# Long convolution of a fused image-and-text block: the length-708 transform done on even and odd samples apart

## The diff under test

Input rows of a block are now taken as even samples (r = 0) and odd samples (r = 1), 118 of each. For the 118 frequencies of half 0 the odd part and the even part are computed apart (two banks in place of one sum); half 0 is even + odd, half 1 is even - odd. ScalarE copies the odd part to SBUF, VectorE forms the six sums and differences per sample (`both_out`), each 118 x 512. The forward matmuls per sample go from 48 to 24. After the products of both halves VectorE forms their sums and differences (`halves`, six operations of 118 x 512), and the inverse then produces the even and the odd outputs separately: 24 matmuls of 118 columns in place of 24 of 236. The forward transform of both halves stands at the place of half 0, the inverse at the place of the second inverse. Loads and views are laid out for even and odd rows.

```diff
-                for part in range(3):
-                    n = 3 * j + part
-                    if n >= 4:
-                        pe.wait_ge(copied, 6 * i + n - 3)
+                for n in range(6):
+                    part, r = n // 2, 1 - n % 2
+                    if n == 4:
+                        pe.wait_ge(odd_out, 3 * i + 1)
+                    if n == 5:
+                        pe.wait_ge(both_out, 6 * i + 2)
...
                     for p, dst, q0, q1 in pieces:
-                        for r in range(2):
-                            for wp, xq in PARTS:
-                                o = mm(dst, dft[:, wp, r, 2 * j + p, :],
...
+                        for wp, xq in PARTS:
+                            o = mm(dst, dft[:, wp, r, p, :],
+                                   vt[:, xq, r, q0:q1, :].rearrange("p q c -> p (q c)"),
+                                   start=((wp, xq) == PARTS[0]), stop=((wp, xq) == PARTS[-1]))
                     o.then_inc(ready, 1)
...
-            def inverse(i, j):
-                if j == 0:
-                    pe.wait_ge(s.vf_done, 6 * i + 5)
-                pe.wait_ge(s.pw_done, 28 * i + 14 * j + 14)
+            def inverse(i):
                 for q in range(NQ):
+                    pe.wait_ge(s.pm_done, 6 * i + 2 * q + 2)
                     for k in range(2):
-                        for f in (2 * j, 2 * j + 1):
-                            o = mm(bk[:, q, k * BL:(k + 1) * BL], xf[j][:, f % 2, q, k * 128:(k + 1) * 128],
-                                   idft[:, f, :], start=(f == 0 and k == 0), stop=(f == 3),
-                                   skip_group_check=True)
-                    if j == 1:
-                        o.then_inc(s.y_ready, 1)
+                        for r in range(2):
+                            for c in range(2):
+                                o = mm(bk[:, q, k * BL + r * T:k * BL + (r + 1) * T],
+                                       (ta, xf1)[r][:, c, q, k * 128:(k + 1) * 128], idft[:, r, c, :],
+                                       start=(k == 0 and r == 0 and c == 0), stop=(c == 1), skip_group_check=True)
+                    o.then_inc(s.y_ready, 1)
...
                 if front:
-                    spectrum_v(i, 0)
+                    spectrum_v(i)
                 if back:
                     down(c, 2, 3)
-                    up(c, 8, 13)
-                if front:
-                    spectrum_v(i, 1)
-                if back:
-                    up(c, 13, 16)
-                if front:
-                    inverse(i, 0)
-                if back:
+                    up(c, 8, 16)
                     down(c, 3, 5)
                 if front:
-                    inverse(i, 1)
+                    inverse(i)
                     output(i)
...
+            def both_out(ready, odd_done, done, i, bank0):
+                for n in range(3):
+                    dve.wait_ge(odd_done, 3 * i + n + 1)
+                    dve.wait_ge(ready, 6 * i + 2 * n + 2)
+                    odd = vo[:, n, 0:2, :] if n < 2 else vo[:, :, 2, :]
+                    even = bk[0:T, bank0(2 * n + 1), :].rearrange("p (x c) -> p x c", x=2)
+                    for j, op in ((0, ALU.add), (1, ALU.subtract)):
+                        v.tensor_tensor(vf[:, j, n, 0:2, :] if n < 2 else vf[:, j, :, 2, :], even, odd, op
+                                        ).then_inc(done, 1)
...
+            def halves(i):
+                for q in range(NQ):
+                    v.tensor_tensor(ta[:, :, q, :], xf0[:, :, q, :], xf1[:, :, q, :], ALU.add).then_inc(s.pm_done, 1)
+                    v.tensor_tensor(xf1[:, :, q, :], xf0[:, :, q, :], xf1[:, :, q, :], ALU.subtract
+                                    ).then_inc(s.pm_done, 1)
...
                 if front:
+                    both_out(s.vf_ready, s.vo_done, s.vf_done, i, lambda n: (2 + n) % 4)
                     for j in range(2):
                         for d in range(NQ):
                             product(i, j, d)
+                    halves(i)
```

More of the change, by code:

```diff
@@ L38 @@
 SPREAD = ((0, T // 16 * 16), (T // 16 * 16, T))
+HALF = T // 2
+EVEN_ODD = tuple((h, lo, hi) for h in range(2) for lo, hi in ((0, 56), (56, HALF)))
 SMALL = dict(ident=128, b1=2, fbias=2, gamma=2, beta=2, fb1=8, gate=30, signs=2, iota_col=1)
@@ L95, in __init__ @@
         self.kraw_ready = sem("kraw_ready")
+        self.kodd_done = sem("kodd_done")
         self.kraw_done = sem("kraw_done")
+        self.idft_done = sem("idft_done")
         self.kf_steps = sem("kf_steps")
@@ L136, in __init__ @@
         self.vf_ready = sem("vf_ready")
+        self.vo_done = sem("vo_done")
         self.vf_done = sem("vf_done")
+        self.pm_done = sem("pm_done")
         self.pw_done = sem("pw_done")
@@ L186, in program @@
         fc2 = sb("fc2", [128, 8, D])
-        dft = sb("dft", [T, 2, 2, 4, T], F32R)
-        idft = sb("idft", [T, 4, BL])
+        dft = sb("dft", [T, 2, 2, 2, T], F32R)
+        idft = sb("idft", [T, 2, 2, T])
+        vo = sb("vo", [T, 2, NQ, D])
         kf = sb("kf", [T, 2, NQ, 2, D])
@@ L249, in program @@
         uc = uc_all[:, :].rearrange("p (m t) -> p m t", m=6)
+        uc_by = uc_all[:, :].rearrange("p (m q t r) -> p m q r t", m=6, q=NQ, r=2)
+        v_by = uc_by[:, 4:6]
         xf = (xf0, xf1)
+        yt_by = vf_all[:, NT * D:NT * D + 2 * L].rearrange("p (h q t r) -> p h q r t", h=2, q=NQ, r=2)
         frames_in = frame_consts[0:NF, 0:V + 2 * KF + 1]
@@ L269, in program @@
         fh2 = uc_all[0:HID + 1, 36 * 2 * KF + L:36 * 2 * KF + 2 * L]
+        fh2_by = fh2.rearrange("p (q t r) -> p q r t", q=NQ, r=2)
         ang = vf_all[0:HID, 0:L].rearrange("p (c t) -> p c t", c=2)
@@ L272, in program @@
         win_raw = vf_all[:, 2 * WID:4 * WID].rearrange("p (k n) -> p k n", k=2)
-        dft_raw = ln_all[:, 2 * D:2 * D + 8 * T]
+        dft_raw = ln_all[:, 2 * D:2 * D + 4 * T]
+        idft_raw = vo[:, 0, 0:2, :].rearrange("p q c -> p (q c)")[:, 0:2 * BL]
         row_raw = setup_all[0:RB, FR * B * V:FR * B * V + D]
@@ L281, in program @@
         filter_loads = [(first, a["filter_first"]), (hidden, a["filter_hidden"])]
-        spectrum_loads = [(dft_raw[lo:hi], a["dft"][lo:hi]) for lo, hi in SPREAD] + \
-            [(decay[lo:hi], a["decay"][lo:hi]) for lo, hi in SPREAD]
+        dft_rows = a["dft"].rearrange("(p r) (h j x) -> h j p r x", r=2, h=2, j=2)
+        decay_rows = a["decay"].rearrange("(p r) (q h) c -> h r p q c", r=2, h=2)
+        spectrum_loads = [(dft_raw[HALF * n + lo:HALF * n + hi, :].rearrange("p (r x) -> p r x", r=2),
+                           dft_rows[n, 0, lo:hi]) for n, lo, hi in EVEN_ODD] + \
+            [(decay[HALF * n + lo:HALF * n + hi, r::2, :], decay_rows[n, r, lo:hi])
+             for n, lo, hi in EVEN_ODD for r in range(2)]
         up_loads = [(small[:], a["small"]), (w1[:], a["w1"]), (w2[:], a["w2"]), (win_raw, a["win"])]
@@ L286, in program @@
         raw_loads = [(row_raw, a["rows"]), (oht_raw, a["interp"])]
-        mat_loads = [(idft[lo:hi], a["idft"][lo:hi]) for lo, hi in SPREAD] + [
+        mat_loads = [(idft_raw[lo:hi].rearrange("p (c n) -> p c n", c=2), a["idft"][lo:hi, 0:2, :])
+                     for lo, hi in SPREAD] + [
             (wout[:], a["wout"]), (bias_raw, a["biases"].partition_broadcast(2))]
@@ L371, in _, with spectrum @@
             mm = nc.tensor.matmul
-            def spectrum(ready, copied, i, j, bank0):
-                for part in range(3):
-                    n = 3 * j + part
-                    if n >= 4:
-                        pe.wait_ge(copied, 6 * i + n - 3)
+            def spectrum(ready, odd_out, both_out, i, bank0):
+                for n in range(6):
[4 more added lines that the diff above has]
+                        pe.wait_ge(both_out, 6 * i + 2)
                     bank = bk[0:T, bank0(n), :]
@@ L383, in spectrum @@
                     for p, dst, q0, q1 in pieces:
-                        for r in range(2):
-                            for wp, xq in PARTS:
-                                o = mm(dst, dft[:, wp, r, 2 * j + p, :],
-                                       vt[:, xq, r, q0:q1, :].rearrange("p q c -> p (q c)"),
-                                       start=(r == 0 and (wp, xq) == PARTS[0]), stop=(r == 1 and (wp, xq) == PARTS[-1]))
+                        for wp, xq in PARTS:
+                            o = mm(dst, dft[:, wp, r, p, :],
+                                   vt[:, xq, r, q0:q1, :].rearrange("p q c -> p (q c)"),
+                                   start=((wp, xq) == PARTS[0]), stop=((wp, xq) == PARTS[-1]))
                     o.then_inc(ready, 1)
@@ L456, in turn_v @@
                         for k in range(2):
-                            t = 2 * q + r
                             o = nc.tensor.transpose(bk[0:T, (3 + q) % 4, r * D + k * 128:r * D + (k + 1) * 128],
-                                                    uc[:, 4 + k, t * T:(t + 1) * T], ident)
```

(72 more changed lines are left out.)

## The computation

```python
u = x @ W_in + b_in
uc = _short_conv(u, short_w, short_b)
x0, x1, v = jnp.split(uc, 3, axis=-1)
v = v * x1
k = _gen_filter(x.shape[1], ...)
v = _causal_fft_conv(v, k, filter_bias)     # out[t] = sum over s <= t of v[s] * filter, per channel
y = v * x0
return y @ W_out + b_out
...
h = h + attn(layernorm(h))
h = h + ffn(layernorm(h))
```

## Baseline

| | |
|---|---|
| median of 3 runs | 777.89 us (774.69 to 778.12) |
| profiled execution | 778.41 us, its span 776.6 us |
| PE (matmul) busy | 732.2 us, 94% |
| PEld (weight load) busy | 664.7 us, 86% |
| DVE busy | 558.4 us, 72% |
| ACT busy | 252.6 us, 33% |
| POOL busy | 74.9 us, 10% |
| forward transform L386, 432 matmul instructions | 83.7 us busy |
| inverse L473, 384 instructions | 84.2 us busy, 16.8 us idle before it, ended by DVE |

### Its profile

How to read it: one execution, slowest core, us unless ns; L and a number is a source line. 1 busy time by engine, 2 the same in 40 slices (tenths; PEclk the granted TensorE clock), 3 DMA queues, 4 the chain that set the end, 5 groups by cost and what they waited for, 6 DMA issues and landing times.

```text
span 776.6 us, 11181 instructions
## 1 busy us (share of the span) xinstructions
PE 732.2 (94%) x4112; PEld 664.7 (86%) x4112; DVE 558.4 (72%) x1034; ACT 252.6 (33%) x455; POOL 74.9 (10%) x56
## 2 busy tenths in 40 slices
PE   7878864999999999999999999999999999999898
PEld 5767663898899898999999899989899999989797
DVE  8897597885967596677778596759667777859600
ACT  1305310272206430463027220643055302731141
POOL 0300111110010100210011001010021001100100
PEclk9959877999999999999999999999999999999999
DMA  9500004000100010000100010001000000000000
GB/s 227 196 2 0 1 1 146 8 1 1 44 27 6 1 45 13 19 0 12 44 19 0 0 43 26 5 0 43 13 19 0 22 34 12 0 12 0 21 17 26
DMA packets 9930, 21.53 MB, mean 28 GB/s; under 512 B 855, under 2 KB 6851, under 8 KB 9270
## 3 DMA queue, kind: packets, MB, share of 16 engines
q1 hardware_dynamic: 9544, 19.98, 8.3%
q10 hardware_dynamic: 366, 1.27, 0.6%
HBM read 15.42 MB, written 5.80 MB: 27 GB/s over the span
## 4 chain that ended last, share of the span: by engine, by line
issue 54%; PE 19%; DVE 10%; POOL 4%; ACT 1%; POOLq 0%; DVEq 0%; ACTq 0%
PE banks L530 5%; PE banks L516 5%; DVE uc L1040 3%; PE banks L445 2%; POOL rs L1194 2%; PE banks L473 2%; POOL rs L1198 2%; PE banks L420 1%; PE banks L487 1%; PE banks L386 1%; DVE uc L1043 1%; DVE xf L1074 1%; DVE ln L1066 1%; DVE ln L1011 1%; ACT uc L713 1%
## 5 line engine op out<-in xcount | busy, mean ns | idle before, releaser
L530 PE MATMUL banks<-fc,at 128*118 128x256 f32 x768 | 173.1, 379 | 0.0
L530 PEld LDWEIGHTS banks<-fc,at 128*118 128x118 f32 x768 | 137.4, 182 | 23.7
L516 PE MATMUL banks<-zt,fc 128*128 128x354 f32 x768 | 130.7, 324 | 0.7 <-DVE zt L1025 0.7
L516 PEld LDWEIGHTS banks<-zt,fc 128*128 128x128 f32 x768 | 123.7, 188 | 1.2 <-DVE zt L1025 0.9
L473 PE MATMUL banks<-idft,xf 118*128 118x236 f32 x384 | 84.2, 378 | 16.8 <-DVE xf L1075 16.8
L445 PE MATMUL banks<-xt,win 128*128 128x356 f32 x576 | 97.4, 326 | 0.8 <-issue 0.7
L783 ACT ACTIVATE at<-banks,small 128x354 f32<-128x354 f32 x128 | 71.2, 556 | 82.4 <-PE banks L516 82.4
L445 PEld LDWEIGHTS banks<-xt,win 128*128 128x128 f32 x576 | 94.1, 188 | 2.2 <-issue 2.1
L473 PEld LDWEIGHTS banks<-idft,xf 118*128 118x128 f32 x384 | 75.8, 200 | 21.8 <-DVE xf L1075 11.1
L386 PE MATMUL banks<-vt,dft 118*118 118x512 f32 (+1 forms) x432 | 83.7, 352 | 3.9 <-DVE vt L855 2.3
L386 PEld LDWEIGHTS banks<-vt,dft 118*118 118x118 f32 x432 | 69.5, 189 | 17.3 <-DVE vt L855 2.6
(11 more groups left out here) (121 smaller groups left out, 869.3 us busy)
## 6 DMA issues: line engine op xcount, KB each, us to landing
out<-res SPq DMA_DIRECT2D x21, 236.0 KB
xp<-in_x SPq DMA_DIRECT2D x8, 588.0 KB, 4.3
setup<-in_fc_q SPq DMA_DIRECT2D x2, 1024.0 KB, 4.8
setup<-in_fc_scales SPq DMA_DIRECT2D x2, 1024.0 KB, 7.4
proj<-in_proj SPq DMA_DIRECT2D x2, 635.2 KB, 15.1
ids<-in_ids SPq DMA_DIRECT2D x8, 128.0 KB, 6.8
w<-in_w SPq DMA_DIRECT2D x1, 768.0 KB, 11.8
vf<-in_win SPq DMA_DIRECT2D x1, 768.0 KB, 18.4
```

Source lines behind the costliest of these rows:

```text
L516: o = mm(bk[:, up_bank(u), 0:CH], fc1[:, wp, k, m * 128:(m + 1) * 128], zt[:, xq, k, ch * CH:(ch + 1) * CH], start=(k == 0 and (wp, xq) == ...
L530: mm(bk[0:T, down_bank(t), (t % 2) * D:(t % 2 + 1) * D], at[:, 8 * (t // 3) + k, (t % 3) * T:(t % 3 + 1) * T], fc2[:, k, :], start=(k == 0 ...
```

## Forecast, written ahead of the run

The prediction took VectorE's products and added sums to bound the changed stretch, leaving TensorE waiting and then slower-clocked. Its sum was 778 + 32 + 5 = 815 us, 8 times in 10 within 797 to 831.

## On the chip

The kernel now needs 5.4% more time.

The changed kernel takes 817.81 us (median of four runs, 817.56 to 819.26) against 776.61 us for the kernel before on the same chip (median of four, one more than in the table above): ratio 1.0536, 95% interval 1.0504 to 1.0568. That is 41.2 us. The profiled executions differ by 39.2 us, with spans of 815.8 and 776.6 us; the one of the kernel before, at 778.41 us, was slower than each of its four timed runs.

A forecast was written before the change was run, and what follows sets the result against it.

The forecast's parts named there:

- TensorE's saving: In each loop pass, TensorE's transforms take 8.4 us less, 59 us over seven passes, all before the wait for VectorE.
- The inverse starts later, by VectorE's sums: In the loop pass, products start at about 439.3 us, closing sums add 1.3 us, inverse starts at about 466.6, before 465.24.
- The inverse runs at half clock for much of its time: Behind about 10 us of TensorE idling in the loop, the inverse takes about 8.2 us, not 5.8.
- Sum per pass: In the loop, the inverse ends near 474.8 against 470.2 us: 4.6 us more per pass, 32 us for seven.
- The one term mis-sized: the start: Ahead of the loop, extra VectorE work stands on the chain and adds 5 us.
- The base: Whole kernel before the change: 778 us, to which the forecast added its loop and start terms.

## Afterwards

### Why the prediction was right

The kernel got slower because the inverse transform waits for VectorE, and the change lengthened what VectorE does ahead of it. The change takes work from TensorE and puts sums and differences on VectorE (67.5 us of them in the whole kernel), in series with the products on whose end the inverse waits. The time that TensorE saves in a pass became a wait of 10.03 us, and the wait cost it its full clock as well. That the inverse waits for VectorE is shown by cutting 5.4 us per sample out of VectorE's products: it took 44.4 us off the changed kernel and only 5.9 us off the kernel before. What the clock costs is shown by filling the wait with 40 useless matmuls: 817.8 became 802.6 us.

Of the 39.2 us between the profiled spans, 31.0 were lost in the seven loop passes and 8.0 ahead of them. The largest part of the 31.0 us is the clock, 16.8 us. The inverse starts 1.32 us later in each pass, about 9.2 us in all. It is also longer behind the wait even at full clock, by 5.46 - 4.78 = 0.68 us a pass, about 4.8 us in all, because all of it now stands there, and before the change only its second half did.

- **TensorE's saving is worth nothing here.** The prediction put its saving at 8.4 us a pass and the wait at some 10 us. The wait measured 10.03 us, and with TensorE's clock kept up by the useless matmuls the inverse took 5.46 us against the 5.8 estimated from a 128-column matmul at 0.125 us. The estimate's 0.121 us for one narrow matmul measured 0.111. The Trainium skill, "TensorE: Matmul & The Clock Gate", section "LDWEIGHTS (loading the stationary operand)", says that a weight load's time goes with its columns; by its formula that is an estimate of 107 ns for 128 columns. The trace agrees at full clock, where a pair of weight load and narrow matmul took 0.111 us; at half clock such a pair took 4.84/22 = 0.22 us, and there the measurement decides.
- **The inverse starts later, by VectorE's sums.** Forecast: 33.0 us after the forward transform's start. Measured: 32.95 us (31.63 before). So 1.32 us later: the products start and end 0.75 us later (they start 5.79 us after the forward transform's start, before 5.04), the first pair of closing operations puts 1.38 us between their end and the inverse, and the 0.81 us that lay there before are gone.
- **The inverse runs at half clock for much of its time.** Forecast 8.2 us, measured 8.00 (5.46 at full clock). The forecast came from the first sample of the kernel before, where 24 wide matmuls took 7.82 us behind 6.07 us of idle time, against 4.94 in a busy stretch. How 8.2 follows from that isn't worked out in it: adding the first sample's 2.88 us to the estimated 5.8 would have given 8.7, so that it came within 0.2 us is in part luck. In the seven passes the inverse took 7.32 to 8.10 us behind the same wait. The Trainium skill, "TensorE: Matmul & The Clock Gate", section "Part 1: The HAM clock gate", names two levels of the clock, 1.2 and 2.4 GHz; the granted clock of 0.50 and 1.00 here agrees.
- **Sum per pass.** Forecast 4.6 us, 32 us for seven. Measured 4.54 us in the pass looked at and 31.0 us for the seven.
- **The one term mis-sized: the start.** The prediction took 5 us for what comes ahead of the loop, without adding it up; it was 8.0 us. Of these, 5.1 us had passed when the first sample's forward transform began (94.11 in place of 89.01 us), 1.9 came from there to the start of the inverse (before, of its second half), and 1.1 in what then runs (the whole inverse, 8.0 us, in place of the second half, 7.0 us). For the filter's transform VectorE does six sums and differences (3.69 us) ahead of the first sample's one-hot (the input of its text embedding), and both filter steps instead of one (2.0 us more) ahead of its short convolution, so that this begins at 78.13 in place of 73.08 us. With the forward part changed alone the first output came 7.6 us later, with the inverse part alone 1.4 us. Such a figure holds to some 2 us: the first sample's forward transform began between 93.6 and 97.6 us in the four kernels with the new forward part and between 87.9 and 89.8 in the three with the old.
- **The base.** The forecast counted its 37 us from 778 us. The median beside the changed kernel was 776.6 us and the difference 41.2 us, so the higher base brought the 815 us 1.4 us closer to 817.8.

Not foreseen was how short a wait can cost the clock. With the forward transform alone changed, the wait in a pass is only 3.03 us, and VectorE's products came only 0.75 us later, within the 0.81 us that they had to spare. But in six of seven passes the clock dropped just behind the wait, and the next 24 matmuls took 6.53 to 6.74 in place of 4.94 us. That kernel came out at 794.3 us where 784 was expected; in the six passes the time from the forward transform to the output was 0.6 to 0.8 us longer than before, in the one that kept its clock 0.1 us, and 7.6 us more lay ahead of the loop. The prediction itself didn't depend on this, since its wait was 10 us.

### What to carry to other kernels

Before trading matmul work for elementwise work, find which engine's chain ends last at the point where the two meet, and add the new operations to that chain one by one. Here a stretch with TensorE 94% busy over the span had under a microsecond of slack on VectorE's side (products ended at 464.43, TensorE came at 465.24), so a cut of 8.4 us on TensorE could gain next to nothing, and what was added to VectorE beyond that slack counted in full: 0.75 us ahead of the products and 1.38 us behind them, less 0.81. A wait of a few microseconds on TensorE has to be priced with the slower clock behind it: 2.5 us in the pass looked at, more than the 1.3 us by which the inverse started later. Not tried was to fill the wait with useful work, feed-forward matmuls that now stand behind the inverse; whether it would bring the kernel to or below the 802.6 us of the useless filling is open.

### What the runs showed of the hardware

- A gap of 3.03 us on TensorE can be enough to lose the full clock, but its length alone doesn't decide. With the forward transform alone changed, seven equal gaps of 3.03 to 3.04 us ended in six drops and one pass at 1.00 throughout. Where it dropped, the clock was 0.97 in the 2 us that hold the end of the gap and the first 0.3 us of matmuls, and 0.59 over the next 4 us. Behind equal gaps of 10.03 us the 48 narrow matmuls took between 7.32 and 8.10 us. With a gap of 4.59 us the clock was 1.00 almost to its end and 0.53 in the 3 us from 462 us on (the matmuls began at 462.28). Windows of the changed kernel with the shortened products:

```profile
459.00:462.00 3.00, 0.00 (x0) 0.00 (x0) 2.93 (x5) 0.00 (x0) 0.00 (x0) 1.00 0.00 0
462.00:465.00 3.00, 2.72 (x13) 2.72 (x13) 3.00 (x6) 0.00 (x0) 0.00 (x0) 0.53 0.00 0
```

So a clock of 1.00 in an idle stretch doesn't mean that what follows runs at it. In the changed kernel itself, with its gap of 10.03 us, the clock fell inside the gap (1.00 up to 481 us, 0.61 over 481 to 487).

- 40 matmuls of 512 columns into a bank that nobody reads, 9.24 us of work for nothing per pass, made the changed kernel 15 us faster than waiting did (802.56 against 817.81 us).
